# A two-layer graph network: half a batch contracted per visit, a ring of four single banks, and a variance term taken from tilted products

### What is the reference?

```python
# layer 0
A_hat = A + I;  d = (sum_j A_hat + 1e-6) ** -0.5
x = layernorm(x + relu((d A_hat d) @ x @ W0.T + b0))
# layer 1
hi = x @ W1[:128];  hj = x @ W1[128:]
h = relu(hi[:, :, None, :] + hj[:, None, :, :] + b1)      # (B, 128, 128, 128)
y = layernorm(h @ W2 + b2) * gamma + beta                 # over the last axis
x = layernorm(x + einsum('bij,bijh->bih', adj, y))
```

### What does the change do?

1. The eight contraction steps of a batch are done in two visits of four steps: those of half 1 of the batch before after group 12, those of half 0 after group 28.
2. The ring becomes four slots of one bank (4 x 128 columns fill a bank exactly) instead of three slots of two banks. TensorE waits for a slot at every group with one form of wait.
3. The 129th column is gone. Instead a constant, the product of each row of the centred `w2` with the direction of `b2` times 1/8, is added to all 128 columns of its row (`w2m`). The mean that bn_stats gives then carries the linear term of the variance; GpSimd reads it from `st` with a factor. The accumulated result is tilted by a constant too, so the last pick also sums its row (`accum_out`) and VectorE takes the mean off (`level`), in place of GpSimd's multiplication by gamma.
4. `uv` and the sum of the weights get PSUM tiles of their own, and small operations move by a few groups.

```diff
-        w2x = sb("w2x", [HID, WX])
+        w2m = sb("w2m", [HID, HID])
...
-        ring = pb("ring", [128, PRING, 2, BANK])
+        ring = pb("ring", [128, RING, BANK])
         contr = pb("contr", [128, UNITS, HID])
         misc = pb("misc", [128, 4, 128])
+        uvp = pb("uvp", [128, 4, 128])
+        wsp = pb("wsp", [128, BANK])
...
-                gp.tensor_tensor(sq[:, :, :].rearrange("p g (b e) -> p (g b) e", e=2), st[:, n0:n0 + HALF * UNITS, 2].rearrange("p (g e) -> p g e", e=2),
-                                 a[:, half * HALF:(half + 1) * HALF, :].rearrange("p g (b w e) -> p (g b) w e", b=2, e=2)[:, :, HID, :],
-                                 ALU.add).then_inc(sq_ready, 1)
+                gp.tensor_scalar(sq[:, :, :].rearrange("p g e -> p (g e)"), st[:, n0:n0 + HALF * UNITS, 1], b2len[:, 2:3], sums[:, 3:4],
+                                 ALU.mult, ALU.add).then_inc(sq_ready, 1)
...
+                    ve.scalar_tensor_tensor(acc[:, m, :], contr[:, m, :], diag4[:, m:m + 1], prev, ALU.mult, ALU.add,
+                                            accum_out=accsum[:, 0:1]).then_inc(contr_free, 1)
+
+            def level(s, part):
+
+                if part == 0:
+                    ve.wait_ge(contr_free, s + 1)
+                    ve.tensor_scalar(accsum[:, 1:2], accsum[:, 0:1], -1.0 / HID, None, ALU.mult).then_inc(acc_mean, 1)
+                else:
+                    ve.wait_ge(acc_mean, s + 1)
+                    ve.scalar_tensor_tensor(ep[:, 1, :], acc[:, UNITS - 1, :], accsum[:, 1:2], gammar[:, :], ALU.add, ALU.mult).then_inc(ep_gamma, 1)
...
+            ve.tensor_scalar(b2dir[:, :], b2c[:, :], b2len[:, 1:2], TILT, ALU.mult, ALU.mult).then_inc(b2s, 1)
+            ve.tensor_scalar(b2len[:, 2:3], sums[:, 2:3], b2len[:, 1:2], 2.0 / TILT, ALU.mult, ALU.mult).then_inc(b2s, 1)
+            ve.wait_ge(b2s, 4)
+            ve.wait_ge(w2s, 3)
+            ve.scalar_tensor_tensor(junk[:, :], w2c[:, :], 1.0, b2dir[:, :], ALU.mult, ALU.mult,
+                                    accum_out=w2tilt[:, :]).then_inc(w2s, 1)
+            ve.wait_ge(w2s, 5)
+            ve.tensor_scalar(w2m[:, :], w2c[:, :], w2tilt[:, :], None, ALU.add).then_inc(w2s, 1)
...
                 ac.activation(a[:, g, :].rearrange("p (b w e) -> p b e w", b=2, e=2),
-                              ring[:, g % PRING, :, 0:2 * WX].rearrange("p b (e w) -> p b e w", e=2), ACT.Copy).then_inc(a_moved, 1)
+                              ring[:, g % RING, :].rearrange("p (b e w) -> p b e w", b=2, e=2), ACT.Copy).then_inc(a_moved, 1)
...
-                if g < 2:
-
-                    pe.wait_ge(a_moved, base - (1 - g))
-                elif g >= PRING:
-                    pe.wait_ge(a_moved, base + (g - PRING + 1))
+                pe.wait_ge(a_moved, base + (g - RING + 1))
                 for e in range(UNITS):
-                    last = pe.matmul(ring[:, g % PRING, e // 2, WX * (e % 2):WX * (e % 2 + 1)], h[:, g % HRING, e, :], w2x[:, :],
+                    last = pe.matmul(ring[:, g % RING, HID * e:HID * (e + 1)], h[:, g % HRING, e, :], w2m[:, :],
                                      start=True, stop=True)
...
+            def contract_half(half, s):
+
+                if half == 0 and not isinstance(s, int):
+                    pe.wait_ge(contr_free, s)
+                pe.wait_ge(w_ready, s * 2 + (1 + half))
+                for step in range(half * HSTEPS, (half + 1) * HSTEPS):
+                    contract(step, s)
...
                 for g in range(GROUPS):
                     products(g, base)
-                    if g % COLG == COLG - 1:
-                        step, before = step_at(g)
-                        contract(step, s - 1 if before else s)
+                    if g == 4:
+                        support(s + 1)
                     if g == 9:
-                        support(s + 1)
-                    if g == 12:
                         linear(s + 1)
-                    if g == 15:
-
-                        pe.wait_ge(lin_scaled, s + 1)
+                    if g == BURST_B:
+                        contract_half(1, s - 1)
+                    if g == 14:
                         sum_w(s - 1)
-                    if g == 20:
-                        pe.wait_ge(wsum_moved, s)
+                    if g == 19:
                         transpose_x1(s + 1)
-                    if g == 22:
+                    if g == 23:
                         project(s + 1)
+                    if g == BURST_A:
+                        contract_half(0, s)
```

More of the change, by code:

```diff
@@ L44, in gnn_two_layer_kernel @@
     EARLY = 8
-    PRING = 3
     BANK = 512
-    WX = HID + 1
+    RING = 4
+    HSTEPS = STEPS // 2
+    BURST_B = 12
+    BURST_A = 28
+    TILT = 1.0 / 8.0
     ZW = 32
@@ L78, in gnn_two_layer_kernel @@
         w2raw = sb("w2raw", [HID, HID])
-        w2x = sb("w2x", [HID, WX])
+        w2c = sb("w2c", [HID, HID])
+        w2m = sb("w2m", [HID, HID])
+        w2tilt = sb("w2tilt", [HID, 1])
+        b2dir = sb("b2dir", [N, HID])
+        b2len = sb("b2len", [N, 4])
+        tiny = sb("tiny", [N, 1])
         b0r = sb("b0r", [N, F])
@@ L105, in gnn_two_layer_kernel @@
         h = sb("h", [HID, HRING, UNITS, N])
-        a = sb("a", [N, GROUPS, UNITS * WX])
+        a = sb("a", [N, GROUPS, UNITS * HID])
         st = sb("st", [N, N, 3])
@@ L117, in gnn_two_layer_kernel @@
         wsum = sb("wsum", [N, 1])
+        accsum = sb("accsum", [N, 2])
         sb2 = sb("sb2", [N, HID])
@@ L177, in gnn_two_layer_kernel @@
         contr_free = sem("contr_free")
+        acc_mean = sem("acc_mean")
         ep_beta = sem("ep_beta")
@@ L191, in gnn_two_layer_kernel @@
         b2s = sem("b2s")
+        b2len_ready = sem("b2len_ready")
         w2s = sem("w2s")
@@ L198, in gnn_two_layer_kernel @@
         N_CONST_L0 = 6 * 16
-        N_FILLED = 13
+        N_FILLED = 14
         BLANKS = (0, 2 * COLG, 16, 20, GROUPS)
+        HALVES = GROUPS // HALF
         block = ctx.enter_context(nc.Block())
@@ L213, in wait_apart @@
             eng.wait_ge(semaphore, value)
-        def step_at(g):
-            k = g // COLG
-            return ((k + 2), True) if k < STEPS - 2 else (k - (STEPS - 2), False)
         @block.sync
@@ L256, in _ @@
             gp.memset(selfeps[:, :], 1.0 + 1e-6).then_inc(filled, 1)
+            gp.memset(tiny[:, :], 1e-30).then_inc(filled, 1)
             gp.memset(z[:, :], 0.0).then_inc(filled, 1)
@@ L299, in gather_var @@
             def gather_var(s, half, count, taken):
-                gp.wait_ge(a_stat, taken)
+                wait_apart(gp, a_stat, taken)
                 n0 = half * HALF * UNITS
-                gp.tensor_tensor(sq[:, :, :].rearrange("p g (b e) -> p (g b) e", e=2), st[:, n0:n0 + HALF * UNITS, 2].rearrange("p (g e) -> p g e", e=2),
-                                 a[:, half * HALF:(half + 1) * HALF, :].rearrange("p g (b w e) -> p (g b) w e", b=2, e=2)[:, :, HID, :],
-                                 ALU.add).then_inc(sq_ready, 1)
+                gp.tensor_scalar(sq[:, :, :].rearrange("p g e -> p (g e)"), st[:, n0:n0 + HALF * UNITS, 1], b2len[:, 2:3], sums[:, 3:4],
+                                 ALU.mult, ALU.add).then_inc(sq_ready, 1)
                 wait_apart(gp, sq_ready, count)
-                gp.tensor_scalar(var_raw[:, :], sq[:, :, :].rearrange("p g e -> p (g e)"), 1.0 / HID, sums[:, 3:4], ALU.mult, ALU.add).then_inc(raw_ready, 1)
+                gp.tensor_tensor(var_raw[:, :], sq[:, :, :].rearrange("p g e -> p (g e)"), st[:, n0:n0 + HALF * UNITS, 2], ALU.add).then_inc(raw_ready, 1)
                 wait_apart(gp, raw_ready, count)
-                gp.tensor_scalar(var[:, :], var_raw[:, :], EPS, None, ALU.max).then_inc(var_ready, 1)
+                gp.tensor_scalar(var[:, :], var_raw[:, :], 1.0 / HID, EPS, ALU.mult, ALU.max).then_inc(var_ready, 1)
             def weights(s, half, count):
@@ L349, in combine @@
                 gp.tensor_tensor(ep[:, 0, :], betar[:, :], rsum[:, ds(s, 1)].broadcast_to([N, HID]), ALU.mult).then_inc(ep_beta, 1)
-                gp.wait_ge(contr_free, s + 1)
-                gp.tensor_tensor(ep[:, 1, :], acc[:, UNITS - 1, :], gammar[:, :], ALU.mult).then_inc(ep_gamma, 1)
                 gp.wait_ge(ep_gamma, s + 1)
@@ L370, in _ @@
             degree(1)
+            gp.wait_ge(b2s, 3)
+            gp.tensor_tensor(b2len[:, 0:1], sums[:, 2:3], tiny[:, :], ALU.add).then_inc(b2len_ready, 1)
+            gp.wait_ge(b2len_ready, 1)
+            gp.tensor_tensor(b2len[:, 1:2], b2len[:, 0:1], neghalf[:, :], ALU.pow).then_inc(b2len_ready, 1)
             gp.memset(a[:, BLANKS[3]:BLANKS[4], :], 0.0).then_inc(blank, 1)
@@ L373, in _ @@
             keep_x1(1)
-            gp.wait_ge(w2s, 5)
+            gp.wait_ge(w2s, 6)
+            gp.wait_ge(b2s, 5)
             with gp.Fori(1, BATCH + 1) as s:
@@ L407, in take_stats @@
                     last = ve.bn_stats(st[:, UNITS * g + 2 * pr:UNITS * g + 2 * pr + 2, :].rearrange("p e c -> p (e c)"),
```

(102 more changed lines are left out.)

### What does the profiler show before the change?

How to read it: one execution, slowest core, us unless ns; L and a number is a source line. 1 busy time by engine, 2 the same in 40 slices (tenths; PEclk the granted TensorE clock), 3 DMA queues, 4 the chain that set the end, 5 groups by cost and what they waited for, 6 DMA issues and landing times.

```text
span 2591.1 us, 77974 instructions
## 1 busy us (share of the span) xinstructions
PE 2559.0 (99%) x21259; PEld 2034.1 (79%) x21259; DVE 2453.3 (95%) x9063; ACT 2377.3 (92%) x6612; POOL 1168.5 (45%) x3381
## 2 busy tenths in 40 slices
PE   7999999999999999999999999999999999999997
PEld 5778777777777777777777877877777777777775
DVE  8999999999999999999999999999999999999996
ACT  6999999999999999999999999999999999999996
POOL 4444444444444444444444444444444444444444
PEclk9999999999999999999999999999999999999999
DMA  2220000000000000000000000000000000000000
GB/s 70 63 63 13 2 2 1 2 1 2 2 1 2 2 1 2 2 1 2 1 2 2 1 2 2 1 2 1 2 2 1 2 2 1 2 1 2 2 1 3
DMA packets 38456, 17.48 MB, mean 7 GB/s; under 512 B 4528, under 2 KB 38448, under 8 KB 38448
## 3 DMA queue, kind: packets, MB, share of 16 engines
q1 hardware_dynamic: 37584, 17.06, 2.3%
q10 hardware_dynamic: 864, 0.33, 0.0%
HBM read 13.18 MB, written 4.19 MB: 7 GB/s over the span
## 4 chain that ended last, share of the span: by engine, by line
PE 98%; DVE 1%; POOL 0%; issue 0%; DMA 0%; SPq 0%; ACT 0%; POOLq 0%; DVEq 0%; ACTq 0%
PE ring L619 74%; PE contr L633 21%; PE misc L641 1%; PE misc L661 1%; PE misc L662 1%; PE misc L649 1%; PE misc L653 1%; PE misc L657 0%; DVE sums L466 0%; DMA betar<-in_beta 0%; DVE st L407 0%; DVE h L400 0%; DVE a L480 0%; SPq L233 0%; POOL eprs L363 0%
## 5 line engine op out<-in xcount | busy, mean ns | idle before, releaser
L619 PEld LDWEIGHTS ring<-w2x,h 128*128 128x128 f32 x16384 | 1890.6, 192 | 397.2 <-DVE h L400 296.4
L619 PE MATMUL ring<-w2x,h 128*128 128x129 f32 x16384 | 2004.9, 279 | 1.8 <-ACT h L531 1.8
L407 DVE BATCH_NORM_STATS2 st<-a 128x6 f32<-128x256 f32 x4098 | 1524.9, 412 | 74.7 <-ACT a L539 61.8
L539 ACT ACTIVATE a<-ring 128x516 f32<-128x516 f32 x2048 | 1310.3, 640 | 170.3 <-PE ring L619 170.3
L531 ACT ACTIVATE h<-uv 128x128 f32<-128x128 f32 x4108 | 1403.0, 396 | 0.0
L400 DVE TENSOR_SCALAR h<-uv 128x128 f32<-128x128 f32 x4108 | 1031.6, 292 | 4.8 <-ACT uv L546 4.8
L633 PE MATMUL contr<-a,z 128*32 128x512 f32 x4160 | 580.9, 630 | 12.1 <-POOL z L340 6.5
L284 POOL TENSOR_SCALAR l0rs<-l0mv 128x1 f32<-128x1 f32 x65 | 18.9, 290 | 599.7 <-DVE l0mv L427 599.7
L361 POOL TENSOR_SCALAR eprs<-epmv 128x1 f32<-128x1 f32 x65 | 18.6, 287 | 309.3 <-DVE epmv L451 309.3
L320 POOL TENSOR_TENSOR nw<-rstd 128x64 f32<-128x64 f32 x387 | 113.2, 292 | 90.6 <-DVE rstd L432 70.4
L326 POOL TENSOR_TENSOR rstd<-nw,rstd 128x64 f32<-128x64 f32 x387 | 139.3, 360 | 32.4 <-POOL nw L324 0.2
(11 more groups left out here) (69 smaller groups left out, 950.3 us busy)
## 6 DMA issues: line engine op xcount, KB each, us to landing
nodes<-in_x SPq DMA_DIRECT2D x64, 64.0 KB, 1.8
adjn<-in_adj SPq DMA_DIRECT2D x64, 64.0 KB, 1.9
adjt<-in_adj_t SPq DMA_DIRECT2D x64, 64.0 KB, 1.9
out<-adjn SPq DMA_DIRECT2D x64, 64.0 KB, 1.5
ident<-in_ident ACTq DMA_DIRECT2D x1, 64.0 KB, 2.0
w0t<-in_w_t ACTq DMA_DIRECT2D x1, 64.0 KB, 2.3
b0r<-in_b ACTq DMA_DIRECT2D x1, 64.0 KB, 2.9
w1a<-in_w ACTq DMA_DIRECT2D x1, 64.0 KB, 2.8
```

Source lines behind the costliest of these rows:

```text
L407: last = ve.bn_stats(st[:, UNITS * g + 2 * pr:UNITS * g + 2 * pr + 2, :].rearrange("p e c -> p (e c)"), a[:, g, 2 * pr * WX:2 * pr * WX + ...
L539: ac.activation(a[:, g, :].rearrange("p (b w e) -> p b e w", b=2, e=2), ring[:, g % PRING, :, 0:2 * WX].rearrange("p b (e w) -> p b e w", ...
L619: last = pe.matmul(ring[:, g % PRING, e // 2, WX * (e % 2):WX * (e % 2 + 1)], h[:, g % HRING, e, :], w2x[:, :], start=True, stop=True)
```

### What were the times without the change?

| what | value |
|---|---|
| median of 3 runs | 2593.68 us (2593.55 to 2594.11) |
| span of the profiled execution, by its profile | 2591.1 us |
| PE (TensorE matmul) busy | 2559.0 us, 99% |
| PEld (weight load, overlaps PE) busy | 2034.1 us, 79% |
| DVE (VectorE) busy | 2453.3 us, 95% |
| ACT (ScalarE) busy | 2377.3 us, 92% |
| POOL (GpSimd) busy | 1168.5 us, 45% |
| share of PE in the chain that ended last | 98% |

### What was expected?

TensorE was taken to bound the kernel, VectorE level with it. A batch going from about 39.8 to 38.8 us takes 64 us off, 1 to 3 us are added ahead of the loop: 2532 us, range 2512 to 2566.

### Faster or slower?

The edit hardly moved the run time (+0.48%).

The changed kernel takes 2605.84 us (median of 4 runs, 2605.59 to 2606.58) against 2593.61 us of the kernel before (median of 4 runs, one more than in the table above). The ratio is 1.0048, 95% interval 1.0033 to 1.0062: it is slower by half a per cent, where 2532 us had been predicted.

The account below looks back on a forecast made before the run.

Parts of the forecast that it names:

- What bounds the kernel: In the loop, TensorE sets the time at 38.4 us a batch, VectorE about level at 38.3, ScalarE near 37.
- Fewer visits: TensorE's contraction in two visits instead of eight: 0.2 us of filling and draining each, 1.2 us a batch saved.
- 128 columns instead of 129: TensorE's product passes: about 0.8 ns less on each of 256 passes, 0.2 us a batch saved.
- the sum for TensorE: TensorE's work in a loop batch after both savings, 38.4 us.
- VectorE's work: Two small operations for the last accumulation's mean add about 0.5 us a batch, bringing VectorE to about 38.3 us.
- The start of the loop: Ahead of the loop, the longer chain preparing the tilted weights adds 1 to 3 us.
- The way to the other side: At the burst, ring runs dry or weights come late: 40.3 us a batch, 2625 us; slower given 0.07.
- The other half: At the burst, a half's weights, ready some four groups after the seed, come after TensorE arrives; no separate size.

### Why was the prediction wrong?

**The main cause.** The change moved a small matmul, the first of layer 0 for the next batch, from after group 9 to after group 4, and put a burst of contraction (four steps in a row) and eight uninterrupted groups of products ahead of it. TensorE now reaches it 2.09 us after GpSimd has begun the 3.58 us chain that makes its operands, and waits 98.7 us in all, 1.58 us in the batch shown. With 13.0 us of new waits for a slot of the ring this is more than the 99.4 us by which TensorE's work shrank, and so the kernel got 12 us slower. With that matmul after group 7 (the second one of layer 0 after 11 instead of 9, and ScalarE's move between them at 7 instead of 5) the kernel took 2511.74 us instead of 2605.84 us, and TensorE's idle time fell by 94.5 us while its busy time stayed within 1.3 us. With the matmul one group earlier, after group 3, it took 2671.97 us. Both conditions are needed: with the matmul still after group 4 and both bursts undone the wait was gone, as TensorE came to it 3.71 us after the chain's start, and the kernel took 2593.71 us.

**What bounds the kernel: right, with the wait away.** TensorE was named as the engine that sets the time, with VectorE nearly level. With the later matmul TensorE works 38.15 us and VectorE 37.85 us of a batch of 38.45 us.

**Fewer visits: about the size forecast, on a working that doesn't carry it.** A visit is one turn from products to contraction and back; six fewer a batch were to save 0.2 us each. Undoing both bursts of the changed kernel brings TensorE's busy time from 2459.6 back to 2558.5 us: 98.9 us / (64 x 6) = 0.26 us per visit; undoing one gives 0.25 us. In the kernel's time it is 0.21 us, from 2511.74 us (two bursts) and 2593.71 us (none), both without the wait. Of the busy time, (4 x 1.04 - 3.74) / 3 = 0.14 us is saved inside a burst for each visit, and by subtraction the rest falls on the products. The forecast's 0.2 us was 1.05 us for a step less 0.85 us; the rate that it quotes, 118 ns for 129 columns, makes 0.94 us of a step and leaves 0.11 us. That the size came out is in part luck. The Trainium skill says in "TensorEngine Tiling (Array Packing)", section Key Properties, that a change of the tiling mode drains TensorE; products with 128 columns of weights and contractions with 32 alternate here, and a cost per visit agrees with that, though no run separates a drain from other costs of the change.

**128 columns instead of 129: wrong.** This was to save 0.2 us a batch, 13 us in all. With the bursts undone and 128 columns kept, TensorE's busy time was 2558.5 us against 2559.0 before, and 32 passes behind a visit read 3.84 us in both, the first line from the kernel before, the second from the one with its bursts undone:

```profile
1207.98 3.84 PE L619 MATMUL ring<-w2x,h 128*128 128x129 f32 x32
...
1216.80 3.84 PE L629 MATMUL ring<-w2m,h 128*128 128x128 f32 x32
```

It brought nothing that is measured. The two misses, one up and one down, left the sum for TensorE near: 38.4 us a batch forecast, 38.16 us of busy time in the stretch from 1208.76 to 1248.70 us.

**VectorE's work: right in kind.** Its two new operations were put at 0.5 us; they take 0.136 and 0.346 us, and the read of the accumulator 0.083 us. Its whole busy time was 2453.3 us before and 2450.1 after. The forecast took 37.7 us a batch for before, where a batch of the trace (1207.98 to 1247.70) has 38.05, and 38.3 for after, where it has 38.00.

**The start of the loop: wrong, and small.** The longer preparation of the weights was to add 1 to 3 us ahead of the loop. The first products start at 23.32 us instead of 24.34.

**The step that failed.** The forecast's sum for a batch had only work in it, and the moves of the small operations "by a few groups" stood in it at nothing. The one wait that the matmul has, for GpSimd, was never set against the new time at which TensorE would come to it. The trace of before had the numbers: the chain ran from 1219.29 to 1222.55 us and the matmul was issued at 1229.13, 6.6 us later. The five groups from 9 to 4 at 0.94 us, and the visit between them at 1.05 us, take 5.8 us of that and leave 0.8 us. Gathering the visits takes more than that: with the matmul after group 4 TensorE came to it 3.71 us after the chain's start with single visits, and 2.09 us after it with the bursts. The chain itself grew from 3.26 to 3.58 us besides. The runs showed 98.7 us of wait in place of none. Without it the kernel takes 2511.74 us, 20 us under the forecast of 2532 us and 0.3 us below its range of 2512 to 2566 us.

**The way to the other side: half right.** The forecast named a ring that runs dry at the burst as the strongest danger, and VectorE is indeed dry there for 1.78 us. With the later matmul alone 0.46 us is left. But the dry stretch doesn't measure the loss: with the later matmul and the burst of half 1 undone, VectorE was dry for 1.54 us a batch while TensorE was 99% busy. What a burst costs seems to depend on the ring: in the kernel before, with three slots, two bursts and nothing else made it 2665.23 us, while four slots with the later matmul give 2511.74 us; no run changed the slots alone. The other half, weights that come too late, did not happen: TensorE waits for weights once, for 9.3 us behind the loop, where it waited 6.5 us before.

What stays open: whether a place after group 5 or 6, or GpSimd making the matmul's operands ahead of the variance, would do as well as group 7; whether one more slot would take the last 0.46 us of VectorE's dry time at the burst; and how the loss of the bursts with three slots divides between slots and the wait for the transposed features.

### What carries over to other kernels?

Gathering work of an engine without slack into bursts paid here per visit saved, but it changed when that engine reached everything else. So after such a move, take each matmul's operands, find in the trace when their chain starts and how long it is, and set this against the new arrival, also for small ones that are worth 0.4 us. Here the fresh wait on the bounding engine was 98.7 us and its removal brought 94.1 us, nearly its full length. The dry stretch of another engine at the burst is not where such a loss is made, and it can stand there with no loss at all.

### What did the runs show of the hardware?

- Changing between products and contraction costs TensorE about 0.25 us of busy time a visit beyond the steps, by three pairs of runs (47.9 us / 192, 98.9 us / 384 and, with the later matmul, 46.9 us / 192 from busy times of 2507.8 and 2460.9 us). A burst of four steps saves only 0.14 us a visit in its own rows; the rest is in the products. In the kernel's time a visit cost 0.18 to 0.21 us (34.5 and 35.4 us / 192, 82.0 us / 384).
- One column less in 129 made no difference to a run of 32 product passes (3.84 us in the kernel before and in the changed one with its bursts undone), nor to one of 40 behind the sum of the weights (4.71 us in the changed kernel, and in the kernel before with its visits gathered into two bursts).
- ScalarE's operations read longer in some of these kernels: in the changed one 422 ns instead of 396 ns for `h`, and 659 instead of 640 ns for the move of a slot, although the slot has 512 elements instead of 516. The bursts don't settle it: with the burst of half 1 undone the two read 406 and 642 ns, with the later matmul besides 424 and 661 ns, and with both bursts undone 406 and 642 ns. The cause is open; it cost nothing that these runs show.
